# A transfer that adds while it writes, in place of GpSimd's addition of x to a chunk's first GELU output

**Profiler page.** One profiled execution on the slowest core, in us unless ns is written; L12 is line 12 of the kernel. 1 busy time (PEld: TensorE's weight loads), 2 busy tenths in 40 slices (PEclk: granted clock), 3 DMA queues, 4 the chain that ended last, 5 costly groups with the idle time before them and its releaser, 6 DMA issues.

```text
span 547.6 us, 7110 instructions
## 1 busy us (share of the span) xinstructions
PE 523.7 (96%) x2340; PEld 416.9 (76%) x2340; DVE 443.6 (81%) x682; ACT 398.1 (73%) x636; POOL 444.1 (81%) x263
## 2 busy tenths in 40 slices
PE   9799999979999999999999999999999999899995
PEld 7387877767887888787887888877887887677783
DVE  8969998994888777998679678899679787797585
ACT  3755453677878778786977878787787878797872
POOL 7999675988879879697878969698796967699973
PEclk9989999999999999999999999999999999999999
DMA  7422233322534433253441434344341235331233
GB/s 279 181 79 77 78 113 116 127 104 78 192 117 154 153 115 117 95 175 116 153 155 48 183 111 160 117 154 149 126 156 51 96 116 192 116 116 39 78 116 116
DMA packets 19812, 68.62 MB, mean 125 GB/s; under 512 B 2368, under 2 KB 3392, under 8 KB 15680
## 3 DMA queue, kind: packets, MB, share of 16 engines
q1 hardware_dynamic: 19776, 68.17, 35.0%
HBM read 51.39 MB, written 16.78 MB: 124 GB/s over the span
## 4 chain that ended last, share of the span: by engine, by line
PE 67%; DVE 13%; POOL 9%; issue 5%; ACT 4%; POOLq 0%; DVEq 0%; ACTq 0%
PE py L441 8%; PE py L433 7%; PE pu L403 7%; PE py L435 7%; PE pu L413 7%; PE pu L408 7%; PE pf L479 7%; PE pf L474 6%; PE pf L461 3%; DVE pu L1068 3%; PE pu L397 3%; POOL rstd L880 2%; POOL st_lo L873 2%; POOL s_lo L887 2%; DVE stats L1098 2%
## 5 line engine op out<-in xcount | busy, mean ns | idle before, releaser
L433 PE MATMUL py<-st_hi,ct_hi 128*128 128x512 f32 x256 | 103.8, 405 | 4.3 <-ACT py L631 4.0
L435 PE MATMUL py<-st_hi,ct_lo 128*128 128x512 f32 x256 | 101.1, 395 | 0.0
L900 POOL TENSOR_TENSOR g<-g 128x1024 f32<-128x1024 f32 x32 | 77.8, 2435 | 22.0 <-ACT g L656 21.9
L656 ACT ACTIVATE g<-py 128x1024 f32<-128x1024 f32 x64 | 65.2, 1018 | 41.3 <-PE py L441 41.3
L900 POOL TENSOR_TENSOR g<-g,x_b 128x1024 f32<-128x1024 f32 x32 | 78.9, 2466 | 18.6 <-ACT g L656 18.6
L873 POOL TENSOR_TENSOR st_lo<-st,st_hi 128x1024 fp32r<-128x1024 f32 x32 | 78.3, 2448 | 15.8 <-ACT st_hi L602 15.8
L1038 DVE TENSOR_TENSOR prod<-pu,tab 128x1024 f32<-128x1024 f32 x32 | 39.2, 1224 | 63.0 <-PE pu L413 61.9
L887 POOL TENSOR_TENSOR s_lo<-g,s_hi 128x1024 fp32r<-128x1024 f32 x32 | 77.0, 2407 | 11.8 <-ACT s_hi L677 11.7
L631 ACT ACTIVATE py<-x_b,d_sb 128x512 f32<-128x512 f32 x124 | 80.8, 682 | 5.5
L441 PE MATMUL py<-st_lo,ct_hi 128*128 128x512 f32 x256 | 70.2, 396 | 2.6 <-POOL st_lo L873 2.6
L403 PE MATMUL pu<-x_hi,bt_hi 128*128 128x512 f32 x208 | 65.2, 395 | 3.6 <-issue 3.6
(11 more groups left out here) (147 smaller groups left out, 1084.9 us busy)
## 6 DMA issues: line engine op xcount, KB each, us to landing
x_b<-x_dram SPq DMA_DIRECT2D x29, 1024.0 KB, 4.9
out_dram<-res SPq DMA_DIRECT2D x64, 256.0 KB, 2.1
x_a<-x_dram SPq DMA_DIRECT2D x28, 512.0 KB, 3.7
x_b<-x_dram SPq DMA_DIRECT2D x4, 512.0 KB, 8.0
g<-bt_dram SPq DMA_DIRECT2D x2, 512.0 KB, 5.8
g<-ct_dram SPq DMA_DIRECT2D x1, 1024.0 KB, 8.9
g<-wt_dram SPq DMA_DIRECT2D x1, 1024.0 KB, 11.7
x_a<-x_dram SPq DMA_DIRECT2D x1, 1024.0 KB, 7.4
```

Source lines behind the costliest of these rows:

```text
L433: nc.tensor.matmul(py[:, k, :], ct_hi[:, 2 * d + c, P * h:P * h + P], st_hi[:, c, :], start=False, stop=False, skip_group_check=True)
L435: nc.tensor.matmul(py[:, k, :], ct_lo[:, 2 * d + c, P * h:P * h + P], st_hi[:, c, :], start=False, stop=False, skip_group_check=True)
L900: nc.gpsimd.tensor_tensor(total, total, other, ALU.add).then_inc(added, 1)
```

**Starting point.**

| what | before |
|---|---|
| time, median of 3 | 549.29 us (548.44 to 549.41) |
| the profiled execution's own time | 549.43 us |
| its span in the profile | 547.6 us |
| PE (TensorE) busy | 523.7 us, 96% |
| POOL (GpSimd) busy | 444.1 us, 81% |
| DVE (VectorE) busy | 443.6 us, 81% |
| ACT (ScalarE) busy | 398.1 us, 73% |
| bytes read from HBM | 51.39 MB |

**Task.**

```python
def _s5(x, ...):
    Bu = x.astype(jnp.complex64) @ B_bar.T
    La = jnp.broadcast_to(Lambda_bar[None, None, :], Bu.shape)
    _, xs = jax.lax.associative_scan(_bin_op, (La, Bu), axis=1)
    ys = jnp.real(xs @ C_tilde.T) + D * x
    return jax.nn.gelu(ys, approximate=False)
...
y_f = _s5(x, ...fwd)
y_b = _s5(jnp.flip(x, axis=1), ...bwd)
attn = y_f + jnp.flip(y_b, axis=1)
...
x = _layernorm(x + attn, axis=-1)
w_ternary = ste_quantize(weight)            # clip(round(w / scale), -1, 1)
scale = jnp.maximum(jnp.mean(jnp.abs(weight)), EPS)
x = _layernorm(x + jnp.einsum('bsi,oi->bso', x, w_ternary * scale), axis=-1)
```

**Change tried.** For the scan that opens a chunk, the addition of x to g is no longer a GpSimd instruction that reads x_b. GpSimd issues a transfer that reads x from HBM and adds it to the half of g in place, 512 KB for each half, 32 in all. A new semaphore for each slot and half of g counts these transfers, and the addition for the second direction waits for it. `added` now counts the second additions only, and the loads of x_b no longer wait for additions.

```diff
         x_first = [[sem(f"x_first_{i}_{e}") for e in range(2)] for i in range(2)]
+        x_added = [[sem(f"x_added_{k}_{e}") for e in range(2)] for k in range(NG)]
...
                 if n == OTHER + 2:
 
                     sp.wait_ge(seeded, HB * (n - 3))
-                    sp.wait_ge(added, 2 * (n - 3))
                 elif n >= 2:
-
                     sp.wait_ge(seeded, HB * (n - 1))
-                    if opens(SCANNED[n - 2]):
-                        sp.wait_ge(added, 2 * (n - 1))
                 sp.dma_start(xb_of(n), x_d[NK * b + c]).then_inc(xb_loaded[n % 2], 16)
...
                     if SECOND[s]:
-                        act.wait_ge(added, 2 * NUMBER[SECONDS[SECOND[s] - 1]] + e + 1)
+                        act.wait_ge(added, 2 * (SECOND[s] - 1) + e + 1)
                     dst = g2[:, e, :, :]
...
-                act.wait_ge(added, 2 * NUMBER[SECOND_OF[key]] + 2)
+                act.wait_ge(added, 2 * SECOND[SECOND_OF[key]] + 2)
                 return g[:, G_SLOT[key], :, W * e:W * e + W]
...
                 total = g[:, G_SLOT[s[0:2]], h, :]
                 pool.wait_ge(gelu_ready, 2 * n + e + 1)
                 if opens(s):
-                    other = xb_of(n)[:, h, :]
+
+                    nc.gpsimd.dma_start(total, x_d[NK * s[0] + s[1], :, h, :], accum_op=ALU.add)\
+                      .then_inc(x_added[G_SLOT[s[0:2]]][e], 16)
                 else:
-                    pool.wait_ge(added, 2 * NUMBER[(s[0], s[1], 1 - s[2])] + e + 1)
-                    other = g2[:, e, :, :]
-                nc.gpsimd.tensor_tensor(total, total, other, ALU.add).then_inc(added, 1)
+                    k = sum(1 for o in SCANNED[:n] if opens(o) and G_SLOT[o[0:2]] == G_SLOT[s[0:2]])
+                    pool.wait_ge(x_added[G_SLOT[s[0:2]]][e], 16 * k)
+                    nc.gpsimd.tensor_tensor(total, total, g2[:, e, :, :], ALU.add).then_inc(added, 1)
```

**Outcome.** Change in run time: -0.33%.

| what | before | after |
|---|---|---|
| time, median, both in the same session (11 runs each) | 550.04 us | 548.15 us |
| ratio after to before, 95% interval | | 0.9967 (0.9957 to 0.9977) |
| span of the profiled execution | 547.6 us | 545.2 us |

The account below looks back on a forecast made before the run. The prediction took TensorE to set the pace where the change acts. From 549.3 us it took 1.0 us of TensorE's waits for GpSimd and gave 0.2 us back for the new queue: 548.5 us, range 545.5 to 552.5.

Parts of the forecast that it names:

- TensorE is the limit, and most of GpSimd's relief lands in waiting: At 280 to 320 us TensorE is busy 39.72 of 40 us; even half of GpSimd's 78.9 us saved lands mostly in waiting.
- Of the 3.9 us that TensorE waits for GpSimd, take 1 us: TensorE's waits for st_lo and s_lo: only the part before the steady stage, behind an opening addition, can be had; 1 us.
- A further 3.1 us wait for ScalarE's last outputs: TensorE's idle time over the whole span before ScalarE's last outputs, 3.1 us; named, with no gain taken from it.
- Give 0.2 us back for the new queue: Start and end of the new queue for GpSimd's transfers: a cost of 0.2 us added to the time.
- An issue is cheaper than the addition: GpSimd's 32 issues of 512 KB transfers: each estimated below the 2.4 us of the addition it replaces.
- the way to the slower side: Issues hold GpSimd about 1.5 us longer than additions, TensorE loses about 0.15 us at each place: about 554 us; slower 0.25.
- The landing stays hidden: Transfers of x into g: landing, 8.0 us for a like load, fits before the second direction's addition about 16 us later.

**Why the prediction was nearly right, and where its gain was too small.**

The prediction gave 548.5 us in a range of 545.5 to 552.5, with no change beyond 0.2% as the likeliest case at 0.47 and faster at 0.28. The time is 548.15 us, and the kernel is 0.33% faster. The range held; the case called likeliest did not come. That the number lies within 0.4 us is in part luck: the forecast was a gain of 0.8 us from 549.3 us, the measured gain is 1.8 us, and in the 11 runs beside the kernel after, the kernel before took 550.04 us.

**The main cause.** TensorE sets the pace, and GpSimd's opening additions delayed it at three places of 32. At one, an addition of 2.41 us stood ahead of the s_lo on which the first feed forward products wait; at two, an addition made GpSimd run late up to the scale factors (rstd) of a norm, so that TensorE's transposes came late by 0.5 us each. With the transfer at those three places alone TensorE's stretch from 121 to 376 us became 2.23 us shorter, of the whole change's 2.42 us, and the time's ratio was 0.9974 (0.9964 to 0.9984). With the transfer at the other 29 alone the ratio was 1.0003 (0.9994 to 1.0012), although GpSimd was busy for 45 us less. With no transfer at all, and only s_lo put ahead of the addition at the first place, that place gave 1.58 us.

**"TensorE is the limit, and most of GpSimd's relief lands in waiting."** Right. GpSimd's busy time fell by 49.6 us, the span by 2.4 us. The Trainium skill, "Perfetto Trace Analysis", section "Optimization Strategy", says to look for the gaps of the engine that one optimizes for and for the instruction whose semaphore update ends them. This case's trace agrees: three gaps hold the gain, and the 45 us less of GpSimd's busy time elsewhere brought none that shows.

**"Of the 3.9 us that TensorE waits for GpSimd, take 1 us."** The wrong term in size. The 3.9 us were 1.3 us for s_lo and 2.6 us for st_lo. The st_lo part stayed at 2.6 us. The s_lo part was all to be had: 1.43 us with the change, and 1.58 us when, in the kernel before, only the order of the addition and s_lo was turned. It is more than the 1.31 us in the list of waits, since that idle time is counted from the modelled end of the product before. Unhindered, products with s_lo start 0.92 us after those with s_hi (with the order turned); in the kernel before, 2.40 us after. That is 1.48 us, and the next group follows 0.09 us later than it does unhindered.

**"A further 3.1 us wait for ScalarE's last outputs", left out of the sum.** The step that failed: this wait was named and put at nothing. The list names only the last engine. The outputs waited for GpSimd's scale factors, these came behind its s_lo and x_lo, and those behind an opening addition; the timeline of those 10 us would have shown it. This chain gave 0.50 + 0.49 us, or 1 us of the 2.4.

**"Give 0.2 us back for the new queue."** Not seen. Without any of the transfers (x left out of the sum) the ratio was 0.9966 (0.9954 to 0.9979), against the change's 0.9967. A cost of up to some 0.7 us would not show in these ratios. The timelines show one, at 122 us: with the issue ahead of s_lo, TensorE took 6.74 us from the one half's first product with C to the other's, or 6.93 us with the transfer at the three places alone, against 6.59 us with the order turned and 6.60 us without the transfers. So no run shows the 0.2 us in the time.

**"An issue is cheaper than the addition", and the way to the slower side.** Right, and with it the danger fell away. The issue took 0.90 us on average, where the slower side needed one about 1.5 us longer than the addition's 2.4 us. The Trainium skill, "Perfetto Trace Analysis", section "DMA Instruction — SWDGE (GPSIMD)", says that the profiled end of such an instruction is the end of writing descriptors, not of moving data. The trace agrees: 0.90 us of busy time, 7.9 us to landing.

**"The landing stays hidden."** Right: the transfers landed after 5.3 to 10.9 us, and nothing in the lists waits for them.

With the three places as the traces show them, and nothing given back, the sum would have been 549.3 - 1.4 - 0.5 - 0.5 = 546.9 us; the timed ratio gives 549.3 * 0.9967 = 547.5 us, and its interval reaches 546.9. Why the timed gain is 0.6 us under that of the two profiles isn't shown.

What stays open: at the two later places GpSimd's lateness and VectorE's small operations, which are stretched beside it, were not tried apart. Near 240 us the timelines give the larger share to GpSimd: measured from TensorE's first product with C just before (239.42 us before, 237.92 after), s_lo begins 0.29 us earlier with the change, and GpSimd waits 0.17 us in place of 0.30 for VectorE before the scale factors.

**What to carry to other kernels.**

When a change takes work from an engine that isn't the limit, count places, not microseconds: follow each gap of the engine that is the limit back through all its links, past the one that the list of waits names, and ask whether the removed instruction stands in that chain. If it does at only a few places, the order of two instructions there may be worth as much: putting s_lo ahead of one addition gave 1.6 us of the 2.4 by the timelines, with no transfer at all, and a time's ratio of 0.998 (0.9968 to 0.9992). In this kernel a transfer that adds on arrival was a cheap replacement: 0.90 us of GpSimd for 2.4, with a landing of up to 10.9 us that nothing waited for.

**What the runs showed of the hardware.**

- Some of VectorE's operations on 128x2 tiles in SBUF were stretched while GpSimd ran its 128x1024 ones. `mean_term` took 1.63 us and `var_e` 2.44 us at 240 us of the kernel before, each ending as a GpSimd operation ended; the same two with GpSimd idle, at 291 us, 0.16 and 0.15 us:

```profile
291.82 0.16 DVE L1108 SCALAR_TENSOR_TENSOR mean_term<-plain_sum 128x2 f32<-128x2 f32 x1
291.90 0.15 DVE L1110 TENSOR_TENSOR var_e<-mv,eps_term 128x2 f32<-128x2 f32 x1
```

  The Trainium skill, "SBUF — State Buffer", section "SBUF: two separate sides", says that VectorE and GpSimd share a pair of SBUF ports, which one of them holds for a whole instruction while the other is blocked, and that this meets VectorE's operations with two inputs in SBUF, or in a two-port mode. The trace agrees: `var_e`, which has two inputs, ended at 244.56 us, s_lo at 244.54, while the two aggregations of the statistics with one input each, at 240.23 us beside x_lo, took 0.30 us together.
- The transfers that add kept the DMA engines busy about twice as long for each byte as the others did: 16.7% of their time for 16.78 MB, 1.0% per MB, against 36.4% for 68.17 MB, 0.53% per MB, on the other queue. Whether the adding or GpSimd's queue makes the difference isn't shown. Loads of 1 MB of x_b took 5.7 us to land, and 5.1 us in the kernel without the transfers that add; no engine waited for them.
- After the same idle stretch of 2.15 us near 120 us TensorE's granted clock stayed at 1.00 (2.4 GHz) in the profiles of the kernel before and of four others, and fell to 0.50 (1.2 GHz) from 122 to 124 us in that of the kernel with the transfer at the other 29 places. It cost nothing there that shows: the products with s_hi began 1.44 us later than in the kernel before, but the next half began at 128.88 us in both, as s_lo came no earlier.
